# Attention with softmax sums loaded ahead of the operand loads, and value matmuls two key tiles behind

## What was changed

Four things change. `load_sums` is issued right behind the stores of a head instead of behind the 13 operand loads. The reciprocal of the sums moves from tile 4 to tile 6. The value matmuls run two key tiles behind the exponentials instead of one: `probs` has four buffers instead of two, the last two tiles of a head run in the first two tiles of the next, and ScalarE's copy of `ps_o` moves from tile 0 to tile 1. GpSimd's scaled tile is written over `f_xn`, and `f_xs` is gone.

```diff
--- before.py
+++ after.py
@@ -68,7 +68,7 @@
 NPAR = 2 + 2 * NBLK
 POOL_STEPS = 15
 BANKS = 3
-TURN_T, PRODUCT_T, SUM_T = 10, 12, 13
+INVERSE_T, TURN_T, PRODUCT_T, SUM_T = 6, 10, 12, 13
 
 
 def ring_plan():
@@ -169,7 +169,7 @@
         qop = sb("qop", [P, SLOTS, S], F16)
         kop = sb("kop", [P, SLOTS, S], F16)
         vop = sb("vop", [P, SLOTS, KB, VE])
-        probs = sb("probs", [P, 2, NJ, QC])
+        probs = sb("probs", [P, SLOTS, NJ, QC])
         maxes = sb("maxes", [P, 2, KB, 2])
         negmax = sb("negmax", [P, KB])
         shift_unit = sb("shift_unit", [P, KB])
@@ -187,7 +187,6 @@
         f_par = sb("f_par", [P, NPAR])
         f_xn = sb("f_xn", [P, D])
         f_xb = sb("f_xb", [P, D])
-        f_xs = sb("f_xs", [P, D])
         f_c2 = sb("f_c2", [P, D])
         f_c4 = sb("f_c4", [P, D])
         f_c6 = sb("f_c6", [P, D])
@@ -430,12 +429,12 @@
                                  ).then_inc(s_fx[(u + 1) % 2], 16)
                 if not first:
                     store_attn(before, up, g)
+                    load_sums(before, up, g)
                 if not first and not (last and u > 0):
                     sp.wait_ge(s_pv, g)
                     nxt = before + 1
                     load_head(nxt // (H // SLOTS), (nxt % (H // SLOTS)) * SLOTS + up, up)
                 if not first:
-                    load_sums(before, up, g)
                     store_inverses(before, up, g)
                 if finish:
                     f = g - H
@@ -532,13 +531,13 @@
                 pool.tensor_scalar(f_xn[:], f_x[:, u % 2], f_par[:, 1:2], f_par[:, 0:1], ALU.add, ALU.mult
                                    ).then_inc(s_fp, 1)
                 pool.wait_ge(s_fp, st + 2)
-                pool.tensor_tensor(f_xs[:].rearrange(blocks, b=NBLK), f_xn[:].rearrange(blocks, b=NBLK),
+                pool.tensor_tensor(f_xn[:].rearrange(blocks, b=NBLK), f_xn[:].rearrange(blocks, b=NBLK),
                                    f_par[:, 2:2 + NBLK].unsqueeze(2).to_broadcast(wide), ALU.mult).then_inc(s_fp, 1)
                 pool.wait_ge(s_fp, st + 3)
                 pool.sem_inc(s_go, 1)
-                pool.tensor_scalar(f_c2[:], f_xs[:], 2.0, -2.0, ALU.min, ALU.max).then_inc(s_fp, 1)
-                pool.tensor_scalar(f_c4[:], f_xs[:], 4.0, -4.0, ALU.min, ALU.max).then_inc(s_fp, 1)
-                pool.tensor_scalar(f_c6[:], f_xs[:], FP4_MAX, -FP4_MAX, ALU.min, ALU.max).then_inc(s_fp, 1)
+                pool.tensor_scalar(f_c2[:], f_xn[:], 2.0, -2.0, ALU.min, ALU.max).then_inc(s_fp, 1)
+                pool.tensor_scalar(f_c4[:], f_xn[:], 4.0, -4.0, ALU.min, ALU.max).then_inc(s_fp, 1)
+                pool.tensor_scalar(f_c6[:], f_xn[:], FP4_MAX, -FP4_MAX, ALU.min, ALU.max).then_inc(s_fp, 1)
                 pool.wait_ge(s_fp, st + 6)
                 pool.tensor_tensor(f_c6[:], f_c6[:], f_c4[:], ALU.subtract).then_inc(s_fp, 1)
                 pool.wait_ge(s_fp, st + 7)
@@ -660,9 +659,9 @@
 
 
                         act.wait_ge(s_sc, n + NJ * t + j + 1)
-                        act.activation(probs[:, t % 2, j], ps_s[:, RING["score", t, j][0]], ACT.Exp,
+                        act.activation(probs[:, t % SLOTS, j], ps_s[:, RING["score", t, j][0]], ACT.Exp,
                                        scale=SCALE).then_inc(s_pr, 1)
-                        if t == 0 and j == 1 and not (isinstance(g, int) and g == 0):
+                        if t == 1 and j == 1 and not (isinstance(g, int) and g == 0):
                             copy_values(g)
                         if t == TURN_T and j == 1:
                             act.wait_ge(s_x1, g + 2)
@@ -765,7 +764,7 @@
                     pe.wait_ge(s_pr, n + NJ * t + NJ + PROBS_BASE)
                 cols = slice(half * QC // 2, (half + 1) * QC // 2)
                 for j in range(NJ):
-                    mm = pe.matmul(ps_o[32 * j:32 * j + VE, cols], vop[:, s, t], probs[:, t % 2, j, cols],
+                    mm = pe.matmul(ps_o[32 * j:32 * j + VE, cols], vop[:, s, t], probs[:, t % SLOTS, j, cols],
                                    start=(t == 0 and half == 0), stop=(t == KB - 1), skip_group_check=True)
                 if t == KB - 1 and half == 1:
                     mm.then_inc(s_pv, 1)
@@ -820,13 +819,14 @@
                             mm.then_inc(s_xm, 1)
                     if t == PRODUCT_T + 1 and finish:
                         project(1).then_inc(s_xm, 1)
-                    if t == 1:
+                    if t == 2:
                         pe.wait_ge(s_or, g)
-                    if t:
-                        values(n, t - 1, u, 0)
+                    if t >= 2:
+                        values(n, t - 2, u, 0)
                     elif not (isinstance(g, int) and g == 0):
-                        values(n - NJ * KB, KB - 1, (u - 1) % SLOTS, 0)
-                        values(n - NJ * KB, KB - 1, (u - 1) % SLOTS, 1)
+                        values(n - NJ * KB, KB - 2 + t, (u - 1) % SLOTS, 0)
+                        if t == 1:
+                            values(n - NJ * KB, KB - 1, (u - 1) % SLOTS, 1)
                     scores(t, 2)
                     maxima(t, 1, 0)
                     scores(t, 3)
@@ -834,12 +834,15 @@
                     if t == PRODUCT_T and finish:
                         pe.wait_ge(s_an, g - H + 2)
                         project(0)
-                    if t:
-                        values(n, t - 1, u, 1)
+                    if t >= 2:
+                        values(n, t - 2, u, 1)
+                    elif t == 0 and not (isinstance(g, int) and g == 0):
+                        values(n - NJ * KB, KB - 2, (u - 1) % SLOTS, 1)
 
             all_heads(head)(pe)
-            for half in range(2):
-                values(NJ * KB * (NG - 1), KB - 1, SLOTS - 1, half)
+            for t in range(KB - 2, KB):
+                for half in range(2):
+                    values(NJ * KB * (NG - 1), t, SLOTS - 1, half)
 
             pe.wait_ge(s_ta, 3)
             pe.wait_ge(s_pr, NJ * KB * NG + PROBS_BASE)
@@ -1049,7 +1052,7 @@
                         if t in ahead:
                             a, tile = ahead[t]
                             take_max(KB * (g + a) + tile, (u + a) % 2, tile, p)
-                    if t == 4 and before:
+                    if t == INVERSE_T and before:
                         dve.wait_ge(s_sl, 16 * g)
                         dve.wait_ge(s_rst, 16 * (g - 1))
                         dve.reciprocal(o_recip[:], o_sum[:]).then_inc(s_ri, 1)
```

## The computation

```python
xn = layernorm(x)                                  # over the last axis, no gain
q, k, v = xn @ w_q.T, xn @ w_k.T, xn @ w_v.T       # 4 x 2048 x 16 heads x 16
weights = softmax(einsum('bqhd,bkhd->bhqk', q, k) * 16 ** -0.5)
attn = einsum('bhqk,bkhd->bqhd', weights, v).reshape(4, 2048, 256) @ w_o.T
ffn = einsum('bsd,od->bso', mxfp4(xn, delta_act), mxfp4(weight, delta_w)) + bias   # blocks of 32
return x + attn + ffn
```

## Where the time went without the edit

| what | value |
|---|---|
| median of 3 runs | 3071.04 us (3065.87 to 3083.88) |
| profiled execution, its own time | 3077.4 us |
| span of its trace | 3075.6 us |
| mean granted clock of TensorE (1 is full) | 0.942 |
| busy share: PE, DVE, ACT, POOL | 92%, 83%, 77%, 24% |
| exponentials (L663): busy, mean of one | 2223.1 us, 595 ns |
| row maxima (L1027): busy, mean of one | 2372.3 us, 1215 ns |
| VectorE idle before the reciprocal (L1055, x63) | 150.1 us, ended by the load of the sums |
| VectorE idle before the row maxima | 228.9 us, 219.7 of it ended by TensorE |
| TensorE idle before the row scores (L741) | 136.5 us, 132.6 of it ended by VectorE |
| share of the chain: value matmuls, scores, operand load issue (L350), load of the sums | 25%, 22%, 11%, 5% |

### Profiler output for the unedited kernel

The page is one execution under the profiler, slowest core; times in us unless marked ns, Lnnn a source line. Parts: engine busy times, 40 slices in busy tenths (PEclk is TensorE's granted clock), DMA queues, the critical chain, the costliest instruction groups (busy, mean ns, idle before and its releaser), DMA issues.

```text
span 3075.6 us, 76422 instructions
## 1 busy us (share of the span) xinstructions
PE 2835.9 (92%) x26052; PEld 825.5 (27%) x26052; DVE 2564.2 (83%) x2634; ACT 2362.4 (77%) x4424; POOL 735.6 (24%) x1218
## 2 busy tenths in 40 slices
PE   7998999999999989999999999999999999999888
PEld 4641222222222222222222222222222222222223
DVE  7769988889998878888888888888888888889871
ACT  3424888888897877888787778788787887878776
POOL 1002212222221221222122212222222122222231
PEclk9987999999999999999999999999999999999999
DMA  5770111101111111111111111111111111111301
GB/s 183 219 228 4 36 35 36 31 27 36 37 36 44 40 33 45 44 33 45 43 46 29 42 47 43 32 43 47 44 34 41 47 38 36 44 46 41 75 17 49
DMA packets 169100, 159.59 MB, mean 52 GB/s; under 512 B 43483, under 2 KB 143195, under 8 KB 168279
## 3 DMA queue, kind: packets, MB, share of 16 engines
q1 hardware_dynamic: 168759, 154.88, 17.7%
HBM read 102.89 MB, written 51.23 MB: 50 GB/s over the span
## 4 chain that ended last, share of the span: by engine, by line
PE 59%; SPq 17%; issue 8%; DVE 7%; DMA 5%; ACT 3%; POOL 1%; DVEq 0%; ACTq 0%; POOLq 0%
PE ps_o L768 25%; PE ps_s L782 22%; SPq L350 11%; DVE maxes L1027 6%; DMA o_sum<-sums 5%; SPq L405 4%; PE ps_s L715 3%; PE ps_m L741 2%; PE ps_s L786 2%; PE ps_s L816 2%; ACT probs L663 2%; SPq L401 1%; PE ps_m L723 1%; ACT o_raw L646 1%; SPq L353 1%
## 5 line engine op out<-in xcount | busy, mean ns | idle before, releaser
L663 ACT ACTIVATE probs<-ps_s 128x512 f32<-128x512 f32 x4096 | 2223.1, 595 | 478.1 <-PE ps_s L782 437.1
L1027 DVE TENSOR_REDUCE maxes<-ps_m 128x1 f32<-128x1024 f32 x2048 | 2372.3, 1215 | 228.9 <-PE ps_m L741 219.7
L741 PE MATMUL ps_m<-kop,qop 48*128 48x512 f16 x4096 | 1335.3, 403 | 136.5 <-DVE maxes L1027 132.6
L782 PE MATMUL ps_s<-qop,kop 50*128 50x512 f16 x4096 | 1321.0, 398 | 56.4 <-issue 38.2
L768 PE MATMUL ps_o<-probs,vop 128*32 128x256 f32 x16384 | 1358.7, 407 | 6.7 <-ACT probs L663 2.3
L768 PEld LDWEIGHTS ps_o<-probs,vop 128*32 128x32 f32 x16384 | 336.8, 110 | 823.4 <-issue 517.6
L782 PEld LDWEIGHTS ps_s<-qop,kop 50*128 50x128 f16 x4096 | 261.6, 94 | 985.6 <-ACT probs L663 864.1
L564 POOL TENSOR_TENSOR a_tile<-a_raw,a_inv 128x256 f32<-128x256 f32 x48 | 35.0, 730 | 1266.1 <-DMA a_inv<-inverses 1266.1
L741 PEld LDWEIGHTS ps_m<-kop,qop 48*128 48x128 f16 x4096 | 259.6, 95 | 219.6 <-DVE maxes L1027 213.0
L509 POOL TENSOR_SCALAR shift_unit<-negmax 128x16 f32<-128x16 f32 x64 | 13.1, 204 | 817.3 <-DVE negmax L1032 817.3
L1055 DVE RECIPROCAL o_recip<-o_sum 128x16 f32<-128x16 f32 x63 | 15.9, 253 | 150.1 <-DMA o_sum<-sums 150.1
(11 more groups left out here) (108 smaller groups left out, 961.5 us busy)
## 6 DMA issues: line engine op xcount, KB each, us to landing
qop<-parts SPq DMA_DIRECT2D x384, 64.0 KB, 2.2
kop<-parts SPq DMA_DIRECT2D x384, 64.0 KB, 2.2
parts<-split SPq DMA_DIRECT2D x64, 256.0 KB, 3.4
values<-vbuf SPq DMA_DIRECT2D x16, 1024.0 KB, 5.8
vop<-values SPq DMA_DIRECT2D x64, 256.0 KB, 2.8
x_in<-x SPq DMA_DIRECT2D x16, 512.0 KB, 6.6
f_x<-x SPq DMA_DIRECT2D x64, 128.0 KB, 2.0
attn<-o_raw SPq DMA_DIRECT2D x252, 32.0 KB, 1.6
```

The source lines that it names most:

```text
L663: act.activation(probs[:, t % 2, j], ps_s[:, RING["score", t, j][0]], ACT.Exp, scale=SCALE).then_inc(s_pr, 1)
L741: mm = pe.matmul(ps_m[:, p, c], qop[MAX_ROW:MAX_ROW + KR, s, tile * P:(tile + 1) * P], kop[MAX_ROW:MAX_ROW + KR, s, (2 * p + c) * QC:(2 * ...
L782: pe.matmul(ps_s[:, RING["score", t, j][0]], kop[0:KS, u, t * P:(t + 1) * P], qop[0:KS, u, j * QC:(j + 1) * QC], start=True, stop=True).th ...
L1027: dve.tensor_reduce(maxes[:, par, tile, p:p + 1], ps_m[:, p], AX.XY, ALU.max).then_inc(s_mx, 1)
```

## On the chip

The edit cost 0.91% of the run time.

The changed kernel takes 3099.82 us, the median of four runs (3089.43 to 3101.5), against 3068.45 us of the kernel before on the same chip. The ratio is 1.0091, 95% interval 1.0055 to 1.0127: slower by 0.9%. Its profiled execution, the fastest of the four, took 3089.43 us with a span of 3087.6 us and a mean granted clock of 0.928; before it was 3077.4 us, 3075.6 us and 0.942.

What follows compares the result with a forecast made beforehand. It took TensorE, VectorE and ScalarE as tied tile by tile, the load of the sums being the wait that ends last. From 3071 us, gains of 60 us in 15 heads and 30 in 48 left about 2980, range 2885 to 3065.

Steps and rivals of the forecast that it cites:

- The wait that goes: VectorE's wait for the load of the sums before the reciprocals, 150.1 us, disappears; first 15 heads gain about 4 us each.
- The loss of the clock behind the old wait: After the wait for the sums, granted clock 0.68 and 0.50 for about eight microseconds, estimated at about 2 us per head.
- The wait that comes: In 48 finishing heads TensorE's turn waits for GpSimd's split: 10 us of chain against about 7 of tiles, about 3 us stall.
- The price of the new wait: The 48 finishing heads trade 4.4 us for some 3.7, gaining 30 us; a clock drop behind the stall was only "perhaps".
- The value matmuls: Running them further behind only loosens a wait on ScalarE that TensorE hardly shows as idle; no gain or cost was counted.
- The other side: New stall and clock drop cost about 1.5 us more per finishing head, 72 us against 60 gained: 3083 us; slower 0.09.
- The figure of 2880 us: If the new stall at TensorE's turn stays but brings no clock drop, the time is near 2880 us.

## Looking back

### Why the prediction was wrong

**The main cause.** The change took one wait off TensorE in each head and put another of about the same size in its place in 47 of 64. The load of the sums ahead of the operand loads is worth 7.5% by itself: alone it measured 0.9253 of the kernel before. The reciprocal two tiles later gives it back: with that added the ratio is 1.0009, and with the value matmuls two tiles behind as well, which is the change, 1.0091. What makes the wait is GpSimd's order: it splits the next head's shift only after it has multiplied a tile by inverses that come from this reciprocal through a store and a load. With the split put ahead of that product and nothing else touched, the changed kernel took 0.9201 of the time before, and TensorE's wait for the split went from 123.6 us to 0.

**The wait that goes.** The prediction took the 150.1 us for which VectorE idled ahead of the reciprocals as removed, and 4 us for each of the first 15 heads, with the clock's share. That held in kind: the wait vanished, and those heads went from 41.35 to 38.25 us. It was 3.1 us each, 46.6 us in all, not 60. The loss of the clock behind the old wait was read somewhat too large: the row in which VectorE is busy 2.46 of 4 us is that of the clock 0.50 alone; in the one of 0.68 it is busy 3.35.

**The wait that comes.** The prediction had it, with 10 us of chain from the reciprocal to the split against 7 us of tiles, and a stall of 3 us. In the trace of the changed kernel the chain took 10.54 us in one head, with a wait of 3.52, and 9.3 in the median of 44, against 7.1 us of tiles; TensorE waited 2.45 us a head (123.6 us in 47 heads, one of them 10.8). That step was right, a little long.

**The price of the new wait.** This step failed first. The prediction let the finishing heads trade 4.4 us for 3.7, a gain of 30 us, with the drop of the clock only as a "perhaps". It gave the old wait of 2.4 us a further 2 us for the clock, and the new stall of 3 us only 0.7, without a reason; with 2 us for both, its own terms would have made these heads slower by 0.6 us each. The runs show about the same price for both: with the load of the sums ahead alone, these heads went from 44.33 to 40.52 us, so the old wait cost 3.8; putting the split first in the changed kernel gave back 4.26 (44.60 to 40.34), so the new one cost 4.3, 2.45 of it the wait. The new wait is followed by half clock like the old one: in one head TensorE was busy 0.80 of 4 us, and the granted clock was then 0.61 and 0.54 for eight. The 1.8 us beyond the wait go with the half clock, which in these 44 heads fell from 256 to 55 us in the same pair of traces. So instead of gaining 30 us the finishing heads went from 44.33 to 44.60 us, in the traces a loss of about 10 us in 45 heads. Such a small loss is not clear of what varies: with the split first in the last heads alone, the unchanged loop took 45.58 us a head in its traced execution. The gain of 30 us is in neither.

**The end.** The prediction had no term for the last heads, and this was the largest thing missed: the last three went from 124.7 to 170.0 us, 45 us lost in the traces, as much as the first 15 heads had gained. After a wait of 2.26 us at the turn of the second last head the granted clock stayed at 0.50 for 95.6 us, with TensorE shown busy 10.00 of every 10 us read from it. There are no row scores and maxima left beside the scores there. With the split put first in the last four heads alone, those three heads took 113.4 us, the stretch that had been at half clock ran at full, and the kernel was about 2% faster than with the change as made. The seven traces agree: in the five where TensorE doesn't wait at this turn the clock is full from there to the last copy of `ps_o`; in the two where it waits, 2.26 and 2.41 us, it stays at half for 95.6. The row scores have ended 4 to 6 us before this turn in all seven, so their end alone doesn't do it. So the wait starts the slow stretch; why the clock doesn't come back in it, when it does in other heads, was not settled. That the row scores and maxima are missing there is a likely reason, and it was not tried.

Together, in the traces: the prediction's 90 us of gain became 12 us of loss, 13 us of the gap from the first 15 heads, 40 from the next 45, 45 from the last three and 3 from the rest. The timed loss is 28 us; where the other 16 arise the traces don't tell.

The Trainium skill, page "TensorE: Matmul & The Clock Gate", section "What's actually happening", says that the default state is throttled and "activity releases the throttle", with two levels. The two levels agree with the trace, 0.50 and 1.00. That activity releases it is not what the last heads show: 95.6 us at 0.50, with TensorE busy 10.00 of 10 us, though the ends of matmuls are modelled in these rows. The measurement decides here.

**The value matmuls.** The prediction gave them no gain of their own, and that held: with the load of the sums ahead, the first 15 heads take 38.23 to 38.35 us with them one tile behind and 38.25 with two. It gave them no cost either, and that was wrong. They move the copy of `ps_o` one tile later and with it the queue of stores and loads in SyncE. With the reciprocal back at tile 4 and the matmuls two tiles behind, the inverses' store was issued 3.2 us after the reciprocal in the median of 44 heads, TensorE still waited 1.84 us a head, and the ratio was 0.9716; with the matmuls one tile behind it was issued after 0.7 us, and the ratio was 0.9253. With the reciprocal at tile 6, as in the change, they matter little: 1.0091 with two tiles, 1.0009 with one.

**The other side.** The way named for a slower kernel, the new wait with a clock drop costing more than the old, at 3083 us, is what happened in direction. Its size was wrong: it put the new wait 1.5 us above the old in each of 48 heads, and the traces show about 0.3 in the next 45 heads and 45 us in the last three. The figure of 2880 us for a stall without a clock drop doesn't come out of the prediction's terms: 4.4 us traded for 3 in 48 heads gives about 2944, and no run tried it.

### What to carry to other kernels

A consumer moved later to hide a load moves all that hangs on it: follow its result to the next engine that waits in order, and count that chain against the tiles left, here 9.3 us against 7.1. Where an engine has two jobs of different urgency, put the one whose operands are there first ahead of the one that waits for a transfer; with the rest of the change as made this was worth nearly 9% (0.9201 against 1.0091 of the kernel before). And price a TensorE wait with the half clock behind it, the new wait like the old, and the last heads by themselves.

### What the runs showed of the hardware

Not expected: a stretch at half clock that doesn't end while TensorE is shown busy throughout, 95.6 us in the changed kernel, and 95.6 us again with the load ahead and the reciprocal at tile 6; in the 44 heads of the loop each stretch at half clock ended after 3.4 to 13.7 us in all seven traces. And with a wait of 2.45 us the kernel lost 4.3 us a head, so a wait's length alone understated it by 1.8 us.
